# The set-up ahead of a graph-convolution tower: another order of loads on two queues

### What is the reference?

```python
def _layer(x, A, W, b, g, be, m, v, relu):
    x = jnp.einsum('btvc,co->btvo', x, W)
    x = jnp.einsum('uv,btvo->btuo', A, x)
    x = x + b
    x = (x - m) * (g * jax.lax.rsqrt(v + EPS)) + be
    ...
x = _layer(x, A, W0, b0, g0, be0, m0, v0, relu=True)    # 3 -> 128
x = _layer(x, A, W1, b1, g1, be1, m1, v1, relu=True)    # 128 -> 128
x = _layer(x, A, W2, b2, g2, be2, m2, v2, relu=False)   # 128 -> 64
return x.mean(axis=2)
...
h = h + attn(layernorm(h))
h = h + experts(layernorm(h))
```

### Which lines change?

SyncE issues four of the small loads, ScalarE the other three and the two broadcast rows. x comes in 20 loads. The first `xcur` load waits for x's first part alone and the second for the first y product; both stand ahead of the late weights on SyncE's queue. ScalarE makes y's high part as soon as its scale is there and issues y's first loads itself. `ahi` and `alo` become two halves of one tile, as do the block matrices, so that one load carries both parts of a piece. VectorE makes y's low part and copies W0's transpose earlier in its chain.

```diff
-XLOADS = 10
+XLOADS = 20
...
+        def load_y(eng, half, parts):
+            for k, part in parts:
+                eng.dma_start(yt[CIN * STACK * k:CIN * STACK * (k + 1), half * YPAD:half * YPAD + GROUP],
+                              part[half * CIN * HALF:(half + 1) * CIN * HALF, :]).then_inc(yt_in[half], 16)
+        high = ((0, yhi), (1, yhi))
+        low = ((2, ylo), (3, ylo))
...
         def _(sp):
-            for t, name in SMALL:
+            for t, name in SMALL[:4]:
                 sp.dma_start(t[:, :], dram[name]).then_inc(s_par, 16)
-            sp.dma_start(bn1row[:, :, :], dram["bn1t"].partition_broadcast(P)).then_inc(s_par, 16)
-            sp.dma_start(bn2row[:, :, :], dram["bn2t"].partition_broadcast(P)).then_inc(s_par, 16)
             for n in range(XLOADS):
                 sp.dma_start(xs[0:V, n * per:(n + 1) * per], ...).then_inc(x_in[n], 16)
+            sp.wait_ge(x_in[0], 16)
+            load_x(slice(0, XCOLS))
+            sp.wait_ge(y_mm, 1)
+            load_x(slice(XCOLS, 2 * XCOLS))
             for t, name in LATE:
                 sp.dma_start(t[:, :], dram[name]).then_inc(s_late, 16)
...
-            sp.wait_ge(s_asplit, 5)
+            sp.wait_ge(s_asplit, 4)
             for b in range(BLOCKS):
                 for row, rows, node, frame in SPANS[b]:
                     c0 = ABASE[b] + frame * V
-                    for dst, src in ((ablkhi, ahi), (ablklo, alo)):
-                        sp.dma_start(dst[row:row + rows, c0:c0 + V], src[node:node + rows, :]).then_inc(s_ablk, 16)
+                    sp.dma_start(ablk[row:row + rows, :, c0:c0 + V], asplit[node:node + rows, :, :]).then_inc(s_ablk, 16)
-            sp.wait_ge(s_stat, 1)
-            load_x(slice(0, XCOLS))
             sp.wait_ge(s_w0x, 1)
             for r in range(STACK):
                 sp.dma_start(w0b[r:YUSED:STACK, r * C:(r + 1) * C], w0x[:, :]).then_inc(s_w0b, 16)
-            sp.wait_ge(y_mm, 1)
-            load_x(slice(XCOLS, 2 * XCOLS))
-            sp.wait_ge(y_split, 1)
-            load_y(0)
-            load_y(1)
...
         def _(act):
+            for t, name in SMALL[4:]:
+                act.dma_start(t[:, :], dram[name]).then_inc(s_par, 16)
+            act.dma_start(bn1row[:, :, :], dram["bn1t"].partition_broadcast(P)).then_inc(s_par, 16)
+            act.dma_start(bn2row[:, :, :], dram["bn2t"].partition_broadcast(P)).then_inc(s_par, 16)
             act.wait_ge(s_var, 1)
             act.activation(root[:, :], vareps[:, :], ACT.Sqrt).then_inc(s_root, 1)
+            act.wait_ge(s_sx, 1)
+            y_high(0)
+            act.wait_ge(y_hi_done, 1)
+            load_y(act, 0, high)
+            act.wait_ge(y_split, 1)
+            load_y(act, 0, low)
+            load_y(act, 1, high + low)
             act.wait_ge(s_set, 1)
-            y_high(0)
...
         def _(v):
...
             v.tensor_copy(w0cols[:, 13:14], w4lo[:, 3:4]).then_inc(s_w0c, 1)
+            v.wait_ge(y_hi_done, 1)
+            v.scalar_tensor_tensor(ylo[:, :], bank[6][0:XCOLS, 0:V], c["sx"][0:XCOLS, :], yhi[:, :],
+                                   ALU.mult, ALU.subtract).then_inc(y_split, 1)
             link(v.tensor_scalar(c["it"], c["pb"], 1.0 / HTOP, None, ALU.mult))
+            v.wait_ge(s_w0t, 1)
+            v.tensor_copy(w0x[:, :], bank[7][0:YFEATS, 0:C // 2].bitcast(F16)).then_inc(s_w0x, 1)
...
         def _(pe):
             pe.matmul(bank[5][:, 0:V], ones[0:V, :], a32[:, :], start=True, stop=True).then_inc(s_abar, 1)
+            y_product(0)
             pe.wait_ge(s_w0c, 1)
             pe.transpose(bank[7][0:YFEATS, 0:C // 2].bitcast(F16), w0cols[:, :], ident16[:, :]).then_inc(s_w0t, 1)
-            y_product(0)
```

More of the change, by code:

```diff
@@ L148, in build @@
         ascaled = sb("ascaled", [V, V])
[L149 to L152, removed]
+        asplit = sb("asplit", [V, 2, V], F16)
+        ahi, alo = asplit[:, 0, :], asplit[:, 1, :]
+        ablk = sb("ablk", [P, 2, ACOLS], F16)
+        ablkhi, ablklo = ablk[:, 0, :], ablk[:, 1, :]
         vareps = sb("vareps", [P, 2 + C + D])
@@ L248, in build @@
         s_w0c = sem("s_w0c")
+        s_sx = sem("s_sx")
         s_w0t = sem("s_w0t")
@@ L346, in build, with load_x @@
                 (wg, "wg"), (eb1, "eb1"), (ew2, "ew2")]
+        per = PADDED * CIN // XLOADS
+        def load_y(eng, half, parts):
[4 more added lines that the diff above has]
+        low = ((2, ylo), (3, ylo))
         @block.sync
         def _(sp):
-            for t, name in SMALL:
+            for t, name in SMALL[:4]:
                 sp.dma_start(t[:, :], dram[name]).then_inc(s_par, 16)
-            sp.dma_start(bn1row[:, :, :], dram["bn1t"].partition_broadcast(P)).then_inc(s_par, 16)
-            sp.dma_start(bn2row[:, :, :], dram["bn2t"].partition_broadcast(P)).then_inc(s_par, 16)
-            per = PADDED * CIN // XLOADS
             for n in range(XLOADS):
                 sp.dma_start(xs[0:V, n * per:(n + 1) * per], dram["x"][:, n * per:(n + 1) * per]).then_inc(x_in[n], 16)
+            def load_x(columns):
+                sp.dma_start(xcur[:, :], xs[0:V, columns]).then_inc(xcur_in, 16)
+            sp.wait_ge(x_in[0], 16)
+            load_x(slice(0, XCOLS))
+            sp.wait_ge(y_mm, 1)
+            load_x(slice(XCOLS, 2 * XCOLS))
             for t, name in LATE:
@@ L399, in iteration @@
                 sp.wait_ge(l0_done, i * GROUPS + GROUPS // 2)
-                load_y(0)
+                load_y(sp, 0, high + low)
                 sp.wait_ge(l0_done, i * GROUPS + GROUPS)
-                load_y(1)
+                load_y(sp, 1, high + low)
             with sp.Fori(0, ITERS - 2) as i:
@@ L620, in _ @@
             v.memset(eb2[:, :], 0.0).then_inc(s_asplit, 1)
-            v.memset(ablkhi[:, :], 0.0).then_inc(s_asplit, 1)
-            v.memset(ablklo[:, :], 0.0).then_inc(s_asplit, 1)
+            v.memset(ablk[:, :, :], 0.0).then_inc(s_asplit, 1)
             v.memset(w0b[:, :], 0.0).then_inc(s_asplit, 1)
@@ L685, in _ @@
             link(v.tensor_scalar(ascaled[:, :], at32[:, :], c["sa"][0:V, :], None, ALU.mult))
-            link(v.tensor_copy(ahi[:, :], ascaled[:, :]))
-            v.tensor_tensor(alo[:, :], ascaled[:, :], ahi[:, :], ALU.subtract).then_inc(s_asplit, 1)
+            link(v.tensor_copy(ahi, ascaled[:, :]))
+            v.tensor_tensor(alo, ascaled[:, :], ahi, ALU.subtract).then_inc(s_asplit, 1)
             link(v.tensor_tensor(c["yb"], top[:, 0:1], top[:, 1:2], ALU.mult))
@@ L692, in _ @@
             link(v.reciprocal(c["ipyb"], c["pyb"]))
-            link(v.tensor_scalar(c["sx"], c["ipyb"], YTOP, None, ALU.mult))
+            v.tensor_scalar(c["sx"], c["ipyb"], YTOP, None, ALU.mult).then_inc(s_sx, 1)
+            v.wait_ge(s_sx, 1)
             link(v.tensor_scalar(c["isx"], c["pyb"], 1.0 / YTOP, None, ALU.mult))
@@ L729, in _ @@
             link(v.tensor_scalar(c["z1"], c["pw"], 1.0 / (HTOP * PSCALE), None, ALU.mult))
-            v.wait_ge(s_w0t, 1)
-            v.tensor_copy(w0x[:, :], bank[7][0:YFEATS, 0:C // 2].bitcast(F16)).then_inc(s_w0x, 1)
             v.wait_ge(s_abar, 1)
@@ L746, in h0_low @@
                                        ALU.max, ALU.subtract).then_inc(split_done, 1)
-            y_low(0)
             h0_low(0, 0)
@@ L1076, in _ @@
             pe.matmul(bank[5][:, 0:V], ones[0:V, :], a32[:, :], start=True, stop=True).then_inc(s_abar, 1)
+            y_product(0)
             pe.wait_ge(s_w0c, 1)
             pe.transpose(bank[7][0:YFEATS, 0:C // 2].bitcast(F16), w0cols[:, :], ident16[:, :]).then_inc(s_w0t, 1)
-            y_product(0)
-            pe.wait_ge(s_ablk, 16 * 2 * sum(len(x) for x in SPANS))
+            pe.wait_ge(s_ablk, 16 * sum(len(x) for x in SPANS))
             pe.wait_ge(s_set, 1)
```

### Where does the old version spend its time?

How to read it: one execution, slowest core, us unless ns; L and a number is a source line. 1 busy time by engine, 2 the same in 40 slices (tenths; PEclk the granted TensorE clock), 3 DMA queues, 4 the chain that set the end, 5 groups by cost and what they waited for, 6 DMA issues and landing times.

```text
span 2905.8 us, 98174 instructions
## 1 busy us (share of the span) xinstructions
PE 2719.8 (94%) x29467; PEld 2221.7 (76%) x29467; DVE 2692.9 (93%) x5348; ACT 2526.7 (87%) x6069; POOL 1931.6 (66%) x2168
## 2 busy tenths in 40 slices
PE   0999999999999999999999999999999968978887
PEld 0888888888888888888888888888888847764444
DVE  6999999999999999999999999999999976459998
ACT  0999999999999999999999999999999931129998
POOL 0788878787888888787878888887878730002232
PEclk9999999999999999999999999999999975559999
DMA  6000000000000000000000000000000000000000
GB/s 139 10 10 10 10 10 10 10 9 10 10 10 10 10 10 10 10 10 10 10 10 10 10 10 10 10 10 10 10 10 10 10 2 0 0 0 6 7 7 9
DMA packets 149421, 34.48 MB, mean 12 GB/s; under 512 B 147758, under 2 KB 148270, under 8 KB 148526
## 3 DMA queue, kind: packets, MB, share of 16 engines
q1 hardware_dynamic: 149404, 34.27, 6.2%
HBM read 9.81 MB, written 2.10 MB: 4 GB/s over the span
## 4 chain that ended last, share of the span: by engine, by line
PE 83%; issue 8%; DVE 4%; POOL 3%; DMA 1%; SPq 1%; POOLq 0%; ACT 0%; DVEq 0%; ACTq 0%
PE bank L1054 39%; PE bank L1070 27%; PE bank L1042 11%; POOL xs L480 2%; PE bank L1036 1%; DMA xs<-in_x 1%; PE bank L1160 1%; PE bank L1143 1%; PE bank L1148 1%; PE bank L1153 1%; DVE xs L880 1%; PE bank L1139 1%; POOL xs L487 0%; POOL xs L489 0%; SPq L371 0%
## 5 line engine op out<-in xcount | busy, mean ns | idle before, releaser
L421 POOL TENSOR_TENSOR ptlo<-pt,pthi 128x375 f16<-128x375 f32 x1640 | 1459.3, 902 | 474.4 <-ACT pthi L519 474.3
L1054 PE MATMUL bank<-ablklo,h0hi 125*128 125x150 f16 (+1 forms) x4920 | 1169.1, 238 | 0.0
L1054 PE MATMUL bank<-ablkhi,h0hi 125*128 125x150 f16 (+1 forms) x4920 | 1133.0, 241 | 0.9 <-DVE h0lo L745 0.9
L1054 PE MATMUL bank<-ablkhi,h0lo 125*128 125x150 f16 (+1 forms) x4920 | 1128.7, 239 | 0.0
L745 DVE SCALAR_TENSOR_TENSOR h0lo<-bank,h0hi 125x384 f16<-125x384 f32 x1640 | 905.2, 552 | 45.2 <-ACT h0hi L514 12.6
L519 ACT ACTIVATE pt<-bank 128x375 f32<-128x375 f32 x1640 | 798.3, 487 | 76.2 <-PE bank L1054 3.6
L514 ACT ACTIVATE h0hi<-bank 125x384 f16<-125x384 f32 x1640 | 827.6, 505 | 7.2 <-PE bank L1042 7.0
L519 ACT ACTIVATE pthi<-bank 128x375 f16<-128x375 f32 x1640 | 798.4, 487 | 0.0
L758 DVE SCALAR_TENSOR_TENSOR q<-bank,col,abar 128x375 f32<-128x375 f32 x1230 | 738.1, 600 | 21.3 <-PE bank L1070 0.9
L1042 PEld LDWEIGHTS bank<-w0b,yt 72*128 72x128 f16 x4920 | 400.3, 100 | 232.5 <-DMA yt<-ylo 73.6
L769 DVE TENSOR_REDUCE hbar<-q 128x750 f32 (+1 forms) x615 | 568.0, 924 | 0.2
(11 more groups left out here) (206 smaller groups left out, 2405.7 us busy)
## 6 DMA issues: line engine op xcount, KB each, us to landing
yt<-yhi SPq DMA_DIRECT2D x820, 8.8 KB
yt<-ylo SPq DMA_DIRECT2D x820, 8.8 KB
xs<-in_x SPq DMA_DIRECT2D x10, 720.7 KB, 21.2
xcur<-xs SPq DMA_DIRECT2D x205, 35.2 KB, 2.2
out<-xs SPq DMA_DIRECT2D x16, 128.0 KB, 2.0
ew<-in_ew SPq DMA_DIRECT2D x3, 512.0 KB
bn1row<-in_bn1t SPq DMA_DIRECT2D x1, 320.0 KB, 3.4
bn2row<-in_bn2t SPq DMA_DIRECT2D x1, 160.0 KB, 5.2
```

What stands on the lines that cost most here:

```text
L421: pool.tensor_tensor(ptlo[:, s % PBUF, :], pt[:, s % PBUF, :], pthi[:, s % PBUF, :], ALU.subtract)\
L1054: mm = pe.matmul(bank[2 + s % 2][:, c0:c0 + width], h[:, s % HBUF, b * C:(b + 1) * C], a[0:BLOCK, ABASE[b]:ABASE[b] + width], start=first, ...
```

### What were the times without the change?

| | us |
|---|---|
| time, median of 3 (2911.65 to 2912.36) | 2911.79 |
| profiled execution, its own time | 2907.66 |
| its span | 2905.8 |
| TensorE busy | 2719.8 (94%) |
| VectorE busy | 2692.9 (93%) |
| first x load issued | 4.89 |
| A's two parts split, first piece issued | 49.34 |
| first tower product (L1042) starts | 70.39 |

### What was predicted before the run?

The serial stretch before the first tower product, mainly SyncE's queue, was taken as the limit the change reaches; its issues and landing summed to a tower start at 62.4 us, 8 us earlier, giving 2903.8 us, 8 times in 10 between 2899.8 and 2907.8.

### What happened to the run time?

About level: a run takes 0.35% less time than it did.

The changed kernel takes 2899.86 us (median of 6 runs, 2899.59 to 2900.36), the kernel before 2910.91 us over the six runs beside it and ahead of it: a ratio of 0.9965, 95% interval 0.9955 to 0.9975. The profiled span falls from 2905.8 to 2898.1 us, and the first tower product starts at 62.51 us in place of 70.39. So 7.9 us are gained ahead of the tower, and the span gains 7.7: almost nothing is won or lost behind it. In the eight profiles of this case the part of the span behind the first tower product is 2833.5 to 2835.6 us long. TensorE is busy for 2719.8 us in both profiles.

A forecast was written before the change was run, and what follows sets the result against it.

The forecast's parts named there:

- SyncE's queue between A's split and the tower: Serial DMA issues ahead of the first tower product; fewer of them there, tower start forecast at 62.4 us, 8 us earlier.
- seven pieces of A: A's loads on SyncE's queue ahead of the tower: seven at 0.8 us each, 5.6 us together.
- w0b's four issues and the landing: Last loads on SyncE's queue before the first tower product: 3.19 us for w0b, then 2.1 us landing.
- The first y product: Its xcur load stands behind x in the same queue, so the product was expected near 43.5 us, not early.
- The late weights: Loads on SyncE waiting for the first y product; with the second xcur, together 8 us, to 51.5 us.
- The feared stall: Late issues stall and spread over 30 us ahead of A's pieces: tower near 84 us, time 2925 us; slower given 0.05.
- vector work ends only about a microsecond earlier: VectorE's work behind x: x lands near 42 us instead of 44.23, but longer reduces let only about a microsecond through.
- The twenty reduces: VectorE's half-size reduces of x carry their fixed part twice: about 29 us for 27.4.
- the cap on the gain: VectorE's last constants, done by 59 us, limit the gain to 11 us, reached if xcur lands early after all.
- the base: Time of the kernel before, 2911.79 us, from which the forecast took 8 us.

### Why was the prediction right, and where it was off?

**The main cause: SyncE's queue between A's split and the tower.** Before, 24 issues of about 0.8 us stood there one behind the other and a landing ended them: 21.05 us from A's first piece to the first tower product. The change leaves 11 issues, 10.73 us; the first piece goes out 2.4 us later, and 7.9 us remain. Undone one at a time in the changed kernel, A's pieces in 14 loads put the tower's start back from 62.51 to 68.47 us (2906.34 us), and y's loads back on SyncE put it to 66.84 us (2903.74 us). The forecast named this queue as the limit and summed it to a tower start at 62.4 us; the trace has 62.51. That it came to 0.1 us is partly luck: seven pieces of A were put at 5.6 us and took 6.22, while w0b's four issues and the landing were put at 3.19 + 2.1 us and took 4.51 up to the tower, because the landing as the chain of waits gives it already holds the last issue. The Trainium skill says, under "DMA: Bandwidth & Descriptors", section "Issuing engines are not separate DMA queues", that starting DMAs from several engines saves only the sequencer's time to start them; the trace agrees (behind w0b on SyncE, the four y loads that the tower needs put its start back by 3.6 us, 3.2 of them their issues), and adds that here this time, not the transfer, was the limit.

**The first y product is not early, but is no longer late.** The forecast held that the first `xcur` load (x's columns for the first y product), on x's own queue, would land only as x ends, and so it did: it was issued at 15.15 us, landed 26.2 us later, and the product ran at 41.4 us (forecast 43.5). That sufficed, since the scale that y's parts need is there only at 51.8 us.

**The late weights: right in size, small in effect.** These loads, used after the tower, now stand ahead of A's pieces. They were forecast to hold SyncE until 51.5 us, and held it until 51.74. A was split at 50.74 us, so they cost a microsecond; with them issued while x still loaded the tower started at 61.37 us (2898.26 us) against 62.62 (2900.74 us) in the changed kernel on the same chip. Their issues were slow there (from 16.66 to 40.29 us), but SyncE had nothing else to do in that time. The feared stall, late issues as slow as `wq`'s 3.82 us before and a tower start near 84 us, did not come: behind x they took 0.35 to 0.69 us each.

**The step that failed: "vector work ends only about a microsecond earlier".** It ended 1.44 us later, at 48.66 us against 47.22 for the last maximum, and 0.7 to 1.1 us later in four more profiles with the same loads ahead of the reduces. The twenty reduces were sized rightly (29.26 us, forecast about 29). Their start was not: it was assumed to move forward as five small loads left the front of SyncE's queue, and did not (19.20 us, and 18.49 to 18.89 in the four others, against 18.65 before). VectorE's work ahead of the reduces waits for all the small loads, of which `bn2row` lands last. This load, now on ScalarE's queue while x runs on SyncE's, was issued 1.8 us earlier (2.64 us for 4.42) but landed 6.8 to 7.5 us after its issue where 5.2 had been. With that, VectorE's last constants, which the tower needs too, were done at 61.54 us (60.8 to 61.2 in the others) and not by 59, and the cap on the gain was 8.9 to 9.6 us, not 11. With the front half of the change undone (small loads ahead of x on one queue, x in 10 loads, late weights right behind the first `xcur` load) the tower started at 59.98 us and the kernel took 2897.24 us: that half, with the late weights' place, costs 2.5 us of what the rear half wins.

**The time is 4 us below the middle of the forecast** (2899.86 against 2903.8), 0.06 us inside the end of its range at 2899.8, though the stretch was forecast to 0.1 us. That it fell inside is luck. The term that was off is the base. The forecast took 8 us from 2911.79 us, the median of three runs of the kernel before; over 27 later runs its median is 2907.91 us (2905.57 to 2912.14), and over 14 more 2906.79. From there the same 8 us lead to 2899 or 2900 us. The changed kernel itself moved less, 2899.86 us and later 2900.74. So the 11 us between the first medians are more than the change is worth: the profiled spans differ by 7.7 us, and the medians of a later comparison by 6.0. What makes runs of the kernel before differ by up to 8 us was not found out.

### What carries over to other kernels?

Where a chain of small SBUF-to-SBUF loads stands between the last input and the first product, count its issues on the queue: each load that is joined with another, or given to an idle engine's queue, saved about a full issue time here (0.7 to 0.9 us). Before starting a large input earlier, look at what the small loads that gate the vector work lose to it: an earlier x brought nothing here, since VectorE's reduces alone took some 27 us and began no earlier. Loads that nobody needs soon belong where the queue waits anyway, not behind a wait that ends late.

### What did the runs show of the hardware?

**A load on a second queue landed later, the larger the other queue's loads were.** `bn2row` (160 KB) landed 5.2 us after its issue (5.3 in a second profile) when it stood ahead of x on the same queue, 6.8 to 7.5 us in five profiles when x ran beside it on the other queue in loads of 360.4 KB, and 12.7 us in the one profile with loads of 720.7 KB, with the same x. The Trainium skill, "DMA: Bandwidth & Descriptors", section "Queues, rings and completion order", says that each DMA engine takes turns between queues, one packet from each. In the DMA records of these traces x moves in pieces of 4920 bytes that take 0.34 us (median) with the smaller loads, and of 9840 bytes that take 0.67 us with the larger. Our reading is that rows of x twice as long make each of its turns longer; the runs agree with that, but the turns themselves are not shown.

**Two halves in one load cost little more than one.** Seven pieces with both parts of A take 0.88 us of the queue each (6.17 / 7), fourteen single ones 0.80 (11.25 / 14), while loads from HBM behind x were issued in 0.35 to 0.69 us.

**A reduce cut in two costs 0.18 us.** Twenty of 1230 elements take 29.26 us, ten of 2460 take 27.43: 1.83 us for ten more instructions, 0.18 each. The Trainium skill, "VectorE: DVE Perf Modes", section "The TRN2 errata — SBUF-src ops pay a fixed extra latency per instruction", says that such a cost falls on each instruction and not on its elements; the trace agrees in kind.
